# Two layers of attention and experts on one core: row maxima of two heads at a time, and the value products in the middle of a slot

## The chip, the core and the metric

The kernel runs on 1 core of one Trainium2 chip. The metric is the device time of one execution in microseconds (us). TensorE (PE in the profile) multiplies, VectorE (DVE) takes maxima and does element-wise work, ScalarE (ACT) takes exponentials and copies, GpSimd (POOL) prepares weights and issues small DMAs, SyncE (SP) issues the other DMAs. PSUM, into which TensorE writes and from which VectorE and ScalarE read, has 8 banks of 512 float32 columns on each of 128 partitions.

## What is computed

`x` is [2, 512, 144]. Two layers follow each other; both have 16 heads of 9 dimensions:

```python
# layer 0
h   = modulate(ln(x), sh_msa, sc_msa)
q, k, v = split_heads(h @ w_qkv + b_qkv)
attn = softmax(q @ k.T * 9 ** -0.5)
x   = x + g_msa * ((attn @ v) @ w_proj + b_proj)
xn  = modulate(ln(x), sh_mlp, sc_mlp)
cw  = top-2 softmax gates of xn @ w_gate (4 experts)
x   = x + g_mlp * sum_e cw_e * (gelu(xn @ w1_e + b1_e) @ w2_e + b2_e)
# layer 1: the same attention, then one dense layer
x   = x + gate_f * (gelu(modulate(ln(x)) @ w_fc1 + b_fc1) @ w_fc2 + b_fc2)
```

The modulation vectors come from `silu(c) @ w_ada + b_ada`.

## The kernel before, in words

**The order of the work** is one list, `SCHED` (written by `schedule()`), and each engine walks it with a program of its own. Queues between engines are counters (semaphores). `S_AT` and `T_AT` number the fills of two rings of PSUM banks; `fill_s(at)` waits until the fill that used the bank before has been read, and `take(at)` on the reader's side waits until the bank is full.

**Three groups of banks.** `S_BANKS` (3 banks) hold scores with queries on the partitions, for the row maxima, and also the results of the projection, the gate, the experts' second product and the transposed attention output. `T_BANKS` (3 banks) hold scores with keys on the partitions, for the exponentials, and everything else that ScalarE copies out. `O_BANKS` (2 banks) hold the sums of probabilities times values of a group of four heads.

**Attention of one layer** is 32 slots, `("slot", n0, g, k)`: group `g` of four heads (0 to 3 for the first batch row, 4 to 7 for the second) and a quarter `k` of the keys. In this text slot (g,k) is that. In a slot

- TensorE issues, for `k4` from 0 to 3, one S fill (line 1432: a 128x512 tile of scores of a head that comes six units later, only for its maxima) and one T fill (line 1451: scores of this slot's head, with the negated maximum of its query added by two extra rows). The two use different halves of the array's rows. After the four come the four value products of the slot before (`second`, line 1262, 128x512 into 32 partitions of one O bank each).
- VectorE takes the maxima (`TENSOR_REDUCE`, line 1041), one S bank each, into `nmax`. Each pair of heads takes two slots; in the slot after it the maxima are split into two bfloat16 parts (`split_max_first`, line 817, after the first maximum; `split_max_second`, line 821, after the second), TensorE turns them (line 1461), ScalarE copies them to `mT` (line 1219), and a DMA of SP (pairs 0 to 7 of a layer) or POOL (line 656) puts them into two rows of `Qs`. Slots with even `k` do this.
- ScalarE takes the exponentials of the four T banks (line 1212) into `prob`. Where group g-1 is complete, it copies its O bank to `oT` (line 1227) at the end of slot (g,1).
- At the end of slot (g,2) TensorE turns `oT` back into one S bank (line 1469), and VectorE divides by the sums (lines 1066, 1068) into `oN`.

Six `max` stages ahead of the first slot of a layer only fill S banks and take maxima. In the last six slots of a layer there are no S fills. Beside the maxima VectorE works off short steps of other stages (`advance()` takes one, `finish()` all): norms, splits into bfloat16 parts, the split of `oN` (`osplit`). A T fill that needs the rows that a DMA brings waits for `m_in` or `m_pool`. Other stages between slots: `turn` (transposes of the normed rows), `proj`, `gate`, `qkv`. Between the two layers' slots lie layer 0's experts (`fc1`, `fc2`, lines 1388 to 1404).

## Time and profile before

| | |
|---|---|
| median of 3 runs | 416.02 us (413.19 to 417.83) |
| the profiled execution | 412.01 us |
| its span, first to last instruction | 410.2 us |
| TensorE busy | 356.7 us (87%) |
| VectorE busy | 296.0 us (72%) |
| ScalarE busy | 218.2 us (53%) |
| GpSimd busy | 118.0 us (29%) |
| mean granted clock of TensorE | 0.957 of full speed |

The profiled execution took 1.8 us more than its span. All durations and start times below are from this one execution. Start times count from the span's start. A busy share near 1 says that an engine has hardly a gap, not that it is at its peak: matmuls overlap in the records, and their ends are modelled. "Idle before" is the gap on the same engine ahead of a group of instructions, with what ended it.

### The profile page before, as it was taken

To read this page: it belongs to the slowest core of one execution; us is meant where nothing else is said; L and a number is where in the kernel's file an instruction comes from. 1 tells how busy PE (TensorE), PEld (TensorE's weight loads), DVE (VectorE), ACT (ScalarE), POOL (GpSimd) and SP (SyncE) were. 2 spreads that over 40 slices of the span, in tenths; PEclk is the share of its full clock that TensorE was granted. 3 is DMA by queue.
4 is the path that set the end of the run, shared out by engine and by line. 5 is a ranking of instruction groups with operands and counts; after the bars stand their busy time and mean duration, and the time that the engine had idled before them with its cause. 6 is when DMAs were issued, how large, how long until landed. Compare 5 with 4: busy or idle time off the path is not lost.

```text
span 410.2 us, 6370 instructions
## 1 busy us (share of the span) xinstructions
PE 356.7 (87%) x2087; PEld 157.4 (38%) x2087; DVE 296.0 (72%) x839; ACT 218.2 (53%) x441; POOL 118.0 (29%) x218
## 2 busy tenths in 40 slices
PE   8889998887868879999999988769698898888996
PEld 5444332221222233776747535313132222222555
DVE  7971899999879755282697266893979998972733
ACT  2344148887858764315253221336668887786330
POOL 4409995888856100000000011110145221210000
PEclk9899999999989998999999999957789999999999
DMA  7034754379000000000003320000342000000001
GB/s 189 10 84 114 189 115 115 92 222 267 3 1 0 3 0 2 0 2 1 2 0 80 100 82 3 1 0 0 84 118 60 5 3 0 3 1 2 1 2 58
DMA packets 20843, 20.63 MB, mean 50 GB/s; under 512 B 6933, under 2 KB 17674, under 8 KB 20810
## 3 DMA queue, kind: packets, MB, share of 16 engines
q1 hardware_dynamic: 14206, 17.20, 15.4%
q0 software_dynamic: 4960, 2.17, 2.7%
q10 hardware_dynamic: 1644, 0.85, 0.8%
q8 instruction: 17, 0.28, 0.3%
q14 instruction: 16, 0.13, 0.1%
HBM read 15.84 MB, written 4.14 MB: 49 GB/s over the span
## 4 chain that ended last, share of the span: by engine, by line
PE 44%; DVE 31%; POOL 15%; issue 5%; DMA 3%; ACT 2%; DVEq 0%; POOLq 0%
DVE nmax L1041 14%; PE bank L1404 10%; PE bank L1388 8%; PE bank L1262 6%; PE bank L1432 3%; PE bank L1414 3%; DVE hN L787 2%; POOL big L561 2%; PE bank L1391 2%; PE bank L1469 2%; DVE hN L747 2%; POOL big L558 2%; POOL big L565 2%; PE bank L1321 1%; POOL big L580 1%
## 5 line engine op out<-in xcount | busy, mean ns | idle before, releaser
L1041 DVE TENSOR_REDUCE nmax<-bank 128x1 f32<-128x512 f32 x256 | 163.1, 682 | 34.6 <-PE bank L1432 34.0
L1212 ACT ACTIVATE prob<-bank 128x512 f32<-128x512 f32 x256 | 133.8, 600 | 43.2 <-PE bank L1451 37.1
L1432 PE MATMUL bank<-Ks,Qs 54*128 54x512 bf16 x256 | 84.9, 397 | 27.1 <-DVE nmax L1041 23.5
L1451 PE MATMUL bank<-Qs,Ks 56*128 56x512 bf16 x256 | 84.5, 398 | 10.7 <-ACT prob L1212 6.1
L656 POOL DMA_DIRECT2D Qs<-mT x48 | 26.7, 557 | 213.2 <-ACT mT L1219 211.9
L1262 PE MATMUL bank<-prob,Va 128*32 128x512 f32 x512 | 74.2, 656 | 0.1
L1193 ACT ACTIVATE big<-bank 128x512 f32<-128x512 f32 (+1 forms) x46 | 27.5, 597 | 58.7 <-PE bank L1391 58.7
L1432 PEld LDWEIGHTS bank<-Ks,Qs 54*128 54x128 bf16 x256 | 19.7, 94 | 100.7 <-DVE nmax L1041 81.5
L1404 PE MATMUL bank<-w,big 128*128 128x144 f32 (+1 forms) x320 | 43.8, 303 | 0.4 <-DVE nmax L1041 0.4
L1404 PEld LDWEIGHTS bank<-w,big 128*128 128x128 f32 (+1 forms) x320 | 37.5, 189 | 5.8 <-DVE nmax L1041 1.0
L1388 PE MATMUL bank<-hTb,w 128*128 128x512 f32 x72 | 37.1, 595 | 0.0
L1006 DVE SCALAR_TENSOR_TENSOR y<-bank,cw,y 128x144 f32<-128x144 f32 x32 | 11.7, 366 | 29.9 <-PE bank L1404 29.7
L1451 PEld LDWEIGHTS bank<-Qs,Ks 56*128 56x128 bf16 x256 | 19.4, 93 | 27.0 <-ACT prob L1212 14.5
L1219 ACT ACTIVATE mT<-bank 16x128 bf16<-16x128 bf16 x32 | 8.5, 266 | 26.0 <-PE bank L1461 25.8
L1391 PE MATMUL bank<-hSb,wstk 99*128 99x512 bf16 (+1 forms) x46 | 17.5, 380 | 0.0
L1262 PEld LDWEIGHTS bank<-prob,Va 128*32 128x32 f32 x512 | 10.5, 111 | 18.0 <-issue 12.3
L1388 PEld LDWEIGHTS bank<-hTb,w 128*128 128x128 f32 x72 | 13.2, 190 | 10.9 <-ACT big L1193 7.7
L1066 DVE RECIPROCAL rec<-bank 128x16 f32<-128x16 f32 x16 | 4.1, 257 | 13.7 <-PE bank L1469 13.7
L1414 PE MATMUL bank<-wfc,big 128*128 128x144 f32 (+1 forms) x80 | 13.1, 306 | 0.0
L747 DVE SCALAR_TENSOR_TENSOR hN<-x,mv,mod 128x144 f32<-128x144 f32 x32 | 11.8, 377 | 1.7 <-ACT mod L1120 0.8
L1469 PE MATMUL bank<-ident,oT 128*128 128x128 f32 x64 | 10.7, 290 | 1.7 <-DVE oT L1060 1.7
L1414 PEld LDWEIGHTS bank<-wfc,big 128*128 128x128 f32 (+1 forms) x80 | 10.6, 188 | 3.3 <-issue 1.3
(175 smaller groups left out, 445.2 us busy)
## 6 DMA issues: line engine op xcount, KB each, us to landing
qk_parts<-prob SPq DMA_DIRECT2D x8, 192.0 KB
mod<-modulation SPq DMA_DIRECT2D x5, 288.0 KB, 5.0
Ks<-qk_parts SPq DMA_DIRECT2D x12, 108.0 KB
Qs<-qk_parts SPq DMA_DIRECT2D x24, 54.0 KB
Qs<-qk_parts SPq DMA_DIRECT2D x36, 36.0 KB
w<-in_L_cond_w_dram SPq DMA_DIRECT2D x3, 432.0 KB, 6.0
w<-in_L_cond_w_dram SPq DMA_DIRECT2D x4, 288.0 KB, 3.0
qk_parts<-staged SPq DMA_DIRECT2D x4, 192.0 KB
```

Of the source, the lines that this page charges most:

```text
L656: pool.dma_start(Qs[n % B][HALF * q + MROW:HALF * q + SROWS, h // 2, :], mT[MPARTS * NT * q:MPARTS * NT * (q + 1), pair % 2, :])\
L747: ins = V.scalar_tensor_tensor(hN[:, k, :], x[:, b, k, :], mv[:, b, k, 0:1], mod[l][:, b, scale, :], ALU.subtract, ALU.mult)
L1041: V.tensor_reduce(nmax[:, half, q * NT + tile:q * NT + tile + 1], bank[:, :], AX.X, ALU.max, negate=True).then_inc(s_free, 1)
L1193: A.activation(hmid[0:rows, c, :], bank[0:rows, :], ACT.Gelu_apprx_tanh).then_inc(t_free, 1)
L1212: A.activation(probs[:, k % 2, j ^ 1, :], bank[:, :], ACT.Exp, scale=SCALE).then_inc(t_free, 1)
L1262: ins = M.matmul(O_BANKS[gn % 2][OW * j:OW * (j + 1), :], Va[b][:, k, h0 + j, :], probs[:, k % 2, j, :], start=(k == 0), stop=(k == NT - 1 ...
L1388: M.matmul(bank[0:rows, :], w[:, lo:lo + rows], h[:, :], start=True, stop=False)
L1391: M.matmul(bank[0:rows, :], stacked(name, lo, lo + rows), s[:, :], start=False, stop=True)\
L1404: ins = M.matmul(bank[:, 0:C], hmid[r0:r1, c, at], w2[r0:r1, chunk * C:(chunk + 1) * C], start=(c == parts[0][0]), stop=(c == parts[-1][0]))
L1414: ins = M.matmul(bank[:, 0:C], hmid[0:rows, c, k * P:(k + 1) * P], wfc2[0:rows, c, :], start=(c == 0), stop=(c == CH1 - 1))
L1432: M.matmul(bank[:, :], Qs[b][rows, p, tile * P:(tile + 1) * P], Ks[b][rows, p, :], start=True, stop=True).then_inc(s_full, 1)
L1451: M.matmul(bank[:, :], Ks[b][rows, p, k * P:(k + 1) * P], Qs[b][rows, p, :], start=True, stop=True).then_inc(t_full, 1)
```

## The change

1. The PSUM banks are dealt out anew: the S ring has 4 banks, allocated as two pairs of adjacent banks (`S_PAIRS`), the T ring keeps 3, and one bank (`O_BANK`) holds the sums of values where there were two.
2. VectorE takes the maxima of two S banks by one instruction, [128, 2, 512] into 2 numbers of `nmax`, waits until both are full and frees both at its end. There are 4 x 32 = 128 such instructions where there were 256.
3. `gate` and the transposed attention output count as two fills of the S ring, so that pairs stay aligned.
4. In a slot, the value products of the slot before are issued ahead of the third S and T fill (`k4 == 2`) and no longer behind the fourth.
5. With one O bank the first value products of a group wait for the copy of the group before (`o_copied`, `gn`, where it was `gn - 1`). ScalarE's copy of that bank is issued ahead of slot (g,1)'s exponentials and no longer behind them.
6. In a slot that splits maxima both steps stand between its two maxima instructions, with one `advance()` between them.

```diff
     elif kind == "gate":
-        s = 1
+        s = 2
...
     if finishes(stage)[1] == 2:
-        s += 1
+        s += 2
...
-        banks = [ctx.enter_context(nc.psum_tensor(f"bank{i}", [P, 512], F32)) for i in range(8)]
-        S_BANKS, T_BANKS, O_BANKS = banks[0:3], banks[3:6], banks[6:8]
+        S_PAIRS = [ctx.enter_context(nc.psum_tensor(f"pair{i}", [P, 2, 512], F32)) for i in range(2)]
+        S_BANKS = [pair[:, k, :] for pair in S_PAIRS for k in range(2)]
+        banks = [ctx.enter_context(nc.psum_tensor(f"bank{i}", [P, 512], F32)) for i in range(4)]
+        T_BANKS, O_BANK = banks[0:3], banks[3]
...
-                    for k in range(NT):
-                        bank = take(s_at + k)
-                        q, tile = tile_of(u, k)
-                        V.tensor_reduce(nmax[:, half, q * NT + tile:q * NT + tile + 1], bank[:, :], AX.X, ALU.max,
-                                        negate=True).then_inc(s_free, 1)
-                        if k == 0 and not odd and u:
+                    ending = not odd and u
+                    for k in range(2):
+                        dve.wait_ge(s_full, s_at + 2 * (k + 1))
+                        _, tile = tile_of(u, 2 * k)
+                        V.tensor_reduce(both(nmax, half)[:, :, tile], S_PAIRS[(s_at // 2 + k) % 2][:, :, :], AX.X,
+                                        ALU.max, negate=True).then_inc(s_free, 2)
+                        if k == 0 and ending:
                             split_max_first(pair - 1, s_at)
-                        elif k == 1 and not odd and u:
+                            advance()
                             split_max_second(pair - 1)
-                        else:
+                            continue
+                        for _ in range(2):
                             advance()
                             if stage[1] and u < B * NH // 2:
                                 advance()
...
+                g, k = finishes(stage)
+                if k == 1 and kind == "slot":
+                    gn = HG * stage[1] + g
+                    act.wait_ge(p_used, NT * (gn + 1))
+                    if gn >= 2:
+                        act.wait_ge(s_full, turned_back(gn - 2))
+                    A.activation(oT[:, gn % 2, :], O_BANK[:, :], ACT.Copy).then_inc(o_copied, 1)
                 if kind == "slot":
...
-                g, k = finishes(stage)
-                if k == 1 and kind == "slot":
-                    gn = HG * stage[1] + g
-                    act.wait_ge(p_used, NT * (gn + 1))
-                    if gn >= 2:
-                        act.wait_ge(s_full, turned_back(gn - 2))
-                    A.activation(oT[:, gn % 2, :], O_BANKS[gn % 2][:, :], ACT.Copy).then_inc(o_copied, 1)
...
-                if k == 0 and gn >= 2:
-                    pe.wait_ge(o_copied, gn - 1)
+                if k == 0 and gn:
+                    pe.wait_ge(o_copied, gn)
                 pe.wait_ge(t_free, T_AT[WHERE[("slot", n0, g, k)]] + G)
                 for j in range(G):
-                    ins = M.matmul(O_BANKS[gn % 2][OW * j:OW * (j + 1), :], Va[b][:, k, h0 + j, :],
+                    ins = M.matmul(O_BANK[OW * j:OW * (j + 1), :], Va[b][:, k, h0 + j, :],
...
                 for k4 in range(NT):
+                    if kind == "slot" and k4 == 2 and stage[2:] != (0, 0):
+                        _, n0, g, k = stage
+                        second(n0, *((g, k - 1) if k else (g - 1, NT - 1)))
...
-                if kind == "slot" and (g or k):
-                    second(n0, *((g, k - 1) if k else (g - 1, NT - 1)))
```

TensorE's order, before: slot (2,1), from the turn of the maxima to the value products. S fills are `bank<-Ks,Qs`, T fills `bank<-Qs,Ks`, value products `bank<-prob,Va`.

```order
L1461 MATMUL bank<-identb,mpart 16x128 [waits t_free,m_split]
L1432 MATMUL bank<-Ks,Qs 128x512 [waits s_free]
L1451 MATMUL bank<-Qs,Ks 128x512 [waits t_free]
L1432 MATMUL bank<-Ks,Qs 128x512 [waits s_free]
L1451 MATMUL bank<-Qs,Ks 128x512 [waits t_free]
L1432 MATMUL bank<-Ks,Qs 128x512 [waits s_free]
L1451 MATMUL bank<-Qs,Ks 128x512 [waits t_free]
L1432 MATMUL bank<-Ks,Qs 128x512 [waits s_free]
L1451 MATMUL bank<-Qs,Ks 128x512 [waits t_free]
L1262 MATMUL bank<-prob,Va 32x512 [waits t_free]
L1262 MATMUL bank<-prob,Va 32x512 x3
```

The same slot on TensorE, after (S fills are `pair<-Ks,Qs` now):

```order
L1466 MATMUL bank<-identb,mpart 16x128 [waits t_free,m_split]
L1439 MATMUL pair<-Ks,Qs 128x512 [waits s_free]
L1458 MATMUL bank<-Qs,Ks 128x512 [waits t_free]
L1439 MATMUL pair<-Ks,Qs 128x512 [waits s_free]
L1458 MATMUL bank<-Qs,Ks 128x512 [waits t_free]
L1266 MATMUL bank<-prob,Va 32x512 [waits t_free,o_copied]
L1266 MATMUL bank<-prob,Va 32x512 x3
L1439 MATMUL pair<-Ks,Qs 128x512 [waits s_free]
L1458 MATMUL bank<-Qs,Ks 128x512 [waits t_free]
L1439 MATMUL pair<-Ks,Qs 128x512 [waits s_free]
L1458 MATMUL bank<-Qs,Ks 128x512 [waits t_free]
```

The value products stand between two S and T fills each, and those of a group's first slot wait for `o_copied` besides.

ScalarE's order, before: the end of slot (g,0), slot (g,1) and the start of slot (g,2); `mT` is the copy of the turned maxima, `oT` the copy of the O bank.

```order
L1219 ACTIVATE mT<-bank 16x128 [waits t_full,m_in2]
L1212 ACTIVATE prob<-bank 128x512 [waits p_used,t_full]
L1212 ACTIVATE prob<-bank 128x512 [waits t_full] x3
L1227 ACTIVATE oT<-bank 128x512 [waits s_full,p_used]
L1212 ACTIVATE prob<-bank 128x512 [waits p_used,t_full]
```

The same place on ScalarE, after:

```order
L1230 ACTIVATE mT<-bank 16x128 [waits t_full,m_in2]
L1212 ACTIVATE oT<-bank 128x512 [waits s_full,p_used]
L1223 ACTIVATE prob<-bank 128x512 [waits p_used,t_full]
L1223 ACTIVATE prob<-bank 128x512 [waits t_full] x3
L1223 ACTIVATE prob<-bank 128x512 [waits p_used,t_full]
```

The copy to `oT` stands ahead of the four exponentials of slot (g,1), where it stood behind them.

VectorE's order, before: slot (g,2), in which a pair's maxima are split and the group before is divided by its sums.

```order
L817 CAST mpart<-nmax 128x2x4 [waits s_free,t_full]
L1041 TENSOR_REDUCE nmax<-bank 128x1 [waits s_full]
L821 TENSOR_TENSOR mpart<-nmax,mpart 128x2x4 [waits m_first]
L1041 TENSOR_REDUCE nmax<-bank 128x1 [waits s_full] x2
L1066 RECIPROCAL rec<-bank 128x16 [waits s_full]
L1068 TENSOR_TENSOR oN<-bank,rec 128x4x36 [waits dve_step]
```

The same slot on VectorE, after:

```order
L819 CAST mpart<-nmax 128x2x4 [waits s_free,t_full]
L823 TENSOR_TENSOR mpart<-nmax,mpart 128x2x4 [waits m_first]
L1044 TENSOR_REDUCE nmax<-pair 128x2 [waits s_full]
L1070 RECIPROCAL rec<-pair 128x16 [waits s_full]
L1072 TENSOR_TENSOR oN<-pair,rec 128x4x36 [waits dve_step]
```

No maxima lie between the two steps of the split any more; one instruction of two banks follows them where three of one bank stood.

## Rows read from the trace of the kernel before

**Rows 1.** The page's part 5: line, engine, shapes, count, busy us, mean ns, idle us.

```profile
L1041 DVE TENSOR_REDUCE nmax<-bank 128x1 f32<-128x512 f32 x256 | 163.1, 682 | 34.6 <-PE bank L1432 34.0
```

**Rows 2.** Stretches: start:end, length, busy by engine (instructions), clock, DMA share, GB/s.

```profile
66.24:77.54 11.30, 9.78 (x76) 2.63 (x72) 10.96 (x23) 9.36 (x20) 8.23 (x18) 1.00 0.33 89
77.54:88.51 10.97, 9.74 (x76) 2.62 (x72) 10.89 (x23) 9.27 (x19) 9.57 (x18) 1.00 0.54 163
88.51:99.48 10.97, 9.73 (x74) 2.61 (x71) 10.89 (x23) 9.28 (x19) 9.37 (x17) 1.00 1.06 297
99.48:112.42 12.94, 9.78 (x76) 2.64 (x72) 11.04 (x23) 9.34 (x19) 10.65 (x21) 1.00 0.14 45
...
261.34:304.55 43.21, 32.89 (x160) 9.44 (x159) 33.06 (x89) 23.61 (x47) 7.38 (x14) 0.72 0.15 38
...
316.06:327.02 10.96, 9.73 (x76) 2.56 (x72) 10.72 (x23) 9.25 (x19) 3.71 (x7) 1.00 0.08 18
```

**Rows 3.** Timeline of TensorE in slots (3,1) and (3,2), layer 0: start, length.

```profile
92.25 0.39 PE L1432 MATMUL bank<-Ks,Qs 54*128 54x512 bf16 x1 [0.21 <-DVE nmax L1041]
...
92.57 1.06 PE L1262 MATMUL bank<-prob,Va 128*32 128x512 f32 x8
93.57 0.60 PE L1451 MATMUL bank<-Qs,Ks 56*128 56x512 bf16 x2
```

**Rows 4.** Timeline of VectorE in the same slots.

```profile
90.31 4.37 DVE L1041 TENSOR_REDUCE nmax<-bank 128x1 f32<-128x512 f32 x7
94.60 0.43 DVE L817 CAST mpart<-nmax 128x8 bf16<-128x8 f32 x1
94.88 0.68 DVE L1041 TENSOR_REDUCE nmax<-bank 128x1 f32<-128x512 f32 x1
95.48 0.15 DVE L821 TENSOR_TENSOR mpart<-nmax,mpart 128x8 bf16<-128x8 f32 x1
95.55 1.27 DVE L1041 TENSOR_REDUCE nmax<-bank 128x1 f32<-128x512 f32 x2
...
97.42 2.48 DVE L1041 TENSOR_REDUCE nmax<-bank 128x1 f32<-128x512 f32 x4
```

**Rows 5.** Timeline of ScalarE in the same slots.

```profile
91.22 0.27 ACT L1219 ACTIVATE mT<-bank 16x128 bf16<-16x128 bf16 x1 [0.20 <-PE bank L1461]
...
93.41 0.63 ACT L1227 ACTIVATE oT<-bank 128x512 f32<-128x512 f32 x1
94.02 2.06 ACT L1212 ACTIVATE prob<-bank 128x512 f32<-128x512 f32 x4
```

**Rows 6.** VectorE: two copies out of PSUM by size (512 and 16 columns).

```profile
376.36 0.69 DVE L1060 COPY oT<-bank 128x512 f32<-128x512 f32 x1 [3.02 <-PE bank L1262]
...
151.58 0.17 DVE L956 COPY lg<-bank 128x16 f32<-128x16 f32 x1 [0.36 <-PE bank L1373]
```

**Rows 7.** Timeline of TensorE and ScalarE in slots (6,3) to (7,1), layer 0, no S fills.

```profile
141.13 0.62 PE L1451 MATMUL bank<-Qs,Ks 56*128 56x512 bf16 x3
142.21 0.39 PE L1451 MATMUL bank<-Qs,Ks 56*128 56x512 bf16 x1 [0.46 <-ACT prob L1212]
142.53 1.06 PE L1262 MATMUL bank<-prob,Va 128*32 128x512 f32 x8
143.52 0.60 PE L1451 MATMUL bank<-Qs,Ks 56*128 56x512 bf16 x3
...
141.56 2.06 ACT L1212 ACTIVATE prob<-bank 128x512 f32<-128x512 f32 x4 [0.32 <-PE bank L1451]
```

**Rows 8.** POOL's and TensorE's timeline around slot (4,0), layer 0.

```profile
99.09 1.14 POOL L656 DMA_DIRECT2D Qs<-mT  x2 [0.29 <-POOL wstk L583]
...
102.43 0.39 PE L1451 MATMUL bank<-Qs,Ks 56*128 56x512 bf16 x2 [2.09 <-DMA Qs<-mT]
```

**Rows 9.** TensorE in slot (5,0), layer 0, while VectorE splits `oN`.

```profile
115.84 0.61 PE L1432 MATMUL bank<-Ks,Qs 54*128 54x512 bf16 x1 [2.48 <-DVE nmax L1041]
...
116.38 1.93 PE L1262 MATMUL bank<-prob,Va 128*32 128x512 f32 x8
```

More of the change, by code:

```diff
@@ L955, in _ @@
                     bank = take(s_at)
-                    V.tensor_copy(lg[:, :, :], bank[:, 0:NT * E].rearrange("p (t e) -> p t e", e=E)).then_inc(s_free, 1)
-                    dve.wait_ge(s_free, s_at + 1)
+                    V.tensor_copy(lg[:, :, :], bank[:, 0:NT * E].rearrange("p (t e) -> p t e", e=E)).then_inc(s_free, 2)
+                    dve.wait_ge(s_free, s_at + 2)
                     me = lg[:, :, :].unsqueeze(3).to_broadcast([P, NT, E, E])
@@ L1068, in _ @@
                     V.tensor_tensor(dst, o[:, :, :, 0:HD], rec[:, :, :].unsqueeze(3).to_broadcast([P, NT, G, HD]),
[L1069 to L1070 removed]
+                                    ALU.mult).then_inc(s_free, 2)
+                    dve.wait_ge(s_free, at + 2)
         @block.scalar
@@ L1466, in _ @@
                     pe.wait_ge(o_copied, gn + 1)
-                    bank = fill_s(S_AT[i + 1] - 1)
+                    bank = fill_s(S_AT[i + 1] - 2)
                     for q in range(NT):
                         ins = M.transpose(bank[:, q * P:(q + 1) * P], oT[:, gn % 2, q * P:(q + 1) * P], ident[:, :])
-                    ins.then_inc(s_full, 1)
+                    ins.then_inc(s_full, 2)
 def kernel(**inputs):
```

8 lines of the change are left out of this document (3 added, 5 removed).

## The prediction, made before the changed kernel ran

> **What bounds the kernel now.** I read the page's costliest groups first, then stretches of about one group of four slots, then the timelines of the three engines. The largest group on VectorE is the row maxima: 256 of 682 ns, 163 us [rows 1]. In a full group (slots (g,0) to (g,3)) VectorE is busy for 10.89 of 10.97 us in layer 0 and for 10.72 of 10.96 in layer 1, TensorE for 9.74, ScalarE for 9.27 [rows 2]. So VectorE sets the pace of such a group, with TensorE close behind it: the fourth S fill waits for the first maxima of its slot (idle 0.21), the value products follow, and behind them the next slot [rows 3]. Where there are no S fills, another loop sets the pace: 1.00 for the value products (142.53 to 143.52), then T fills; the fourth T fill waits for the first exponential (idle 0.46), and the slot takes 143.52 - 141.13 = 2.39 us [rows 7].
>
> **The maxima of two banks.** One of 512 columns starts (4.37 - 0.68) / 6 = 0.61 us after the other in a row of seven, and (2.48 - 0.68) / 3 = 0.60 in a row of four [rows 4]; I take 0.60. What 512 more columns cost is not shown for this operation; copies out of PSUM of 512 and 16 columns take 0.69 and 0.17, so 1.05 ns a column, 0.54 for 512 [rows 6]. A double one takes 0.68 + 0.54 = 1.22 and starts the next after 0.60 + 0.54 = 1.14. That saves 2 x 0.60 - 1.14 = 0.06 us a pair, 8 x 0.06 = 0.5 a group, 128 x 0.06 = 7.7 in all, as long as VectorE sets the pace. From both sides: 0.60 + 0.60 = 1.20 to the next saves nothing (the dearer end; a two-bank pattern might cost that), 2 x 0.68 - 1.22 = 0.14 a pair is the most.
> The Trainium skill ("VectorE: DVE Perf Modes", section on the fixed extra latency per instruction) gives an instruction from PSUM a fixed 120 cycles at 0.96 GHz beside its columns and advises large tiles. An estimate by it would be 128 x 0.125 = 16 us saved. The starts 0.60 us apart in rows 4 show that most of the fixed part is hidden already between neighbours, and I go by them.
>
> **The split of the maxima.** Before, the copy adds 94.88 - 94.60 = 0.28 and the subtraction 95.55 - 95.48 = 0.07 [rows 4], with maxima between them that hide how long the subtraction waits for the copy. Now it waits in the open. I take 0.37 together, and 0.6 (0.43 of the copy and 0.15 of the subtraction, rows 4) as the dear end.
>
> **Value products in the middle of a slot: the loop that they close.** The third T fill of slot i now stands behind the value products of slot i-1, and the value products of slot i wait for slot i's fourth exponential. Followed round: value products 1.00 (92.57 to 93.57, rows 3); T fill to its exponential 94.02 - 93.57 = 0.45 [rows 3, 5]; third exponential to fourth (2.06 - 0.60) / 3 = 0.49; the fourth 0.60; to the next instruction of TensorE 0.05 (141.56 + 0.60 to 142.21) [rows 7]. Sum 1.00 + 0.45 + 0.49 + 0.60 + 0.05 = **2.59 us a slot**. The loop before had T fills 0, 1 and 2 issued ahead of ScalarE's work, so that it was 2.39 where VectorE did not hold it. This is no count of work: ScalarE has only two T banks full while TensorE does the value products, 0.98 us of exponentials, and then waits 0.45 for the third.
>
> **The first slot of a group.** Ahead of slot (g,1)'s exponentials ScalarE now copies the O bank, and the products of slot (g,0) wait for it, since there is one bank. After the fourth exponential begins: 0.49 to the next start, 0.16 for the copy of the turned maxima (my estimate: it ends 0.27 after its start [rows 5], and the next starts before its end, as after the larger copies), 0.63 for `oT` [rows 5], 0.05. That is 1.33 where 0.60 + 0.05 = 0.65 stood: 2.59 + 0.67 = **3.26** from products to products.
>
> **The third slot.** From the products of slot (g,0): value products 1.00, one fill 0.22 (four in a row from 141.13 take about that each, rows 7), fill to maxima 0.43, then double maxima of (g,1) 1.14, first of (g,2) 1.14, split 0.37, second 1.22, 0.06 to TensorE, whose next S fill stands in the same order as the T fills and products behind it, 0.45 for two fills each. Sum 1.00 + 0.22 + 0.43 + 1.14 + 1.14 + 0.37 + 1.22 + 0.06 + 0.45 = **6.03** for two slots (2 x 2.59 = 5.18 would be the T loop). A whole group: 3.26 + 6.03 + 2.59 = **11.88 us, where it was 10.97**: 0.91 more, although VectorE has 0.5 less to do.
>
> **The sum, against the profiled execution (412.0; its span 410.2).**
> - Layer 0, groups 1 to 3: 3 x 11.88 = 35.6 for 33.2 (11.30 + 10.97 + 10.97): +2.4 [rows 2]. Group 0, with no copy yet and a DMA wait at its start: +0.3.
> - Group 4 took 12.94 [rows 2], since T fill 3 waited 2.09 for a DMA that POOL issues at 99.09, behind its own weights [rows 8]. POOL's time hardly depends on the slots; in slots that come 2.7 later the wait is gone: 11.88 - 12.94 = -1.1.
> - Group 5, with the split of `oN` and two transposes: TensorE idled 2.48 us for the maxima and came back slow, 1.93 for products of 1.06 [rows 9, 3]. With four S banks it fills all it has and does the products under that split: -0.1, its gain eaten by the order behind.
> - Groups 6 and 7 and their tail: slots without maxima go from 2.39 to 2.59, but `proj`, `turn` and `gate` now lie between the fourth T fill and the products, in a gap of 2.59 - 1.00 - 0.45 = 1.1 us where TensorE has nothing else: -0.5.
> Together +1.0 in layer 0.
> - Max stages between expert products (two with a split): there the turn waits for the subtraction, and the expert products stand behind the turn. The subtraction began 0.60 + 0.28 + 0.60 = 1.48 after the first maxima [rows 4]; now 1.14 + 0.28 after them, and they begin one fill (0.22) later, since they need two banks: 1.64. With what the other four stages wait for the second bank I take 0.1 each over six stages: +0.6.
> - 261.34 to 304.55, where clock and VectorE's norms set the time (33.06 of 43.21 busy, clock 0.72, rows 2): 0.
> - Layer 1: slot (1,3) -0.8 (its products move into the next slot's middle), group 2 +0.4, groups 3 and 4 2 x 0.92 = +1.8, group 5 +0.9 (its split of `oN` is short, little is hidden), groups 6 and 7 +0.8: together +3.1.
> Sum 1.0 + 0.6 + 3.1 = **+4.7**, so 416.7 for a profiled execution like this one. The median of the runs shown is 416.02, 4.0 above the profiled one; the runs lie from 413.19 to 417.83. On the median: 416.0 + 4.7 = **420.7 us**. Bounds: the maxima's price (0 to 0.14 a pair, here -0.3 to +1 us, since they lie in the third slot's chain only), the split (0.23 more in some 14 slots, +3), and the hidden parts of groups 4 to 7 (-3 to +3): 416 to 427.
>
> **Rivals.**
> - *VectorE goes on setting the pace.* For it: 10.89 busy of 10.97 [rows 2]. Against it: the loop of 2.59 needs only that the semaphores mean what the order shows. If ScalarE ran ahead enough, a group would be 10.97 - 0.5 = 10.5, some eight full groups 4 us less, with the max stages 412: **412**, faster or level.
> - *The loop is there, but slack elsewhere eats it.* POOL's and DMA's times [rows 8], the expert products and the stretch at clock 0.72 don't move with slots. If layer 1 behaves as I take layer 0, twice +1.0 less what the max stages gain: +1, **417**.
> - *The clock falls.* TensorE would be busy 9.74 of 11.88, 0.82. After the idle 2.48 us its products took 1.93 for 1.06 [rows 9]; the stretch at clock 0.72 had it busy for 0.76 of the time [rows 2]. Against it: slots (6,3) to (7,1) run at the fast pace, products 1.06, with gaps as long [rows 7]. If the slots of one layer ran at the lower level, 0.87 more a slot for the products alone in some 12 slots: +10, **430**.
> The Trainium skill ("TensorE: Matmul & The Clock Gate", "Part 1: The HAM clock gate") says that a busy array runs at 2.4 GHz and an idle one falls to 1.2; by it the short gaps of this loop are harmless, and the rows agree.
>
> **How the numbers follow.** Chances: my forecast 0.50, VectorE's pace 0.14, slack 0.26, clock 0.10. Faster by over 1% (under 411.9) 0.13, most of the first rival's; slower by over 1% (over 420.2) 0.49: over half of the forecast's, the clock's, a little of slack; within 1% 0.38. One per cent is about what a measurement of this kernel can tell from no change. The range reaches from the first rival's 412, a little under it, to short of the clock's 430: 411 to 428.
>
> **What would show it.** Products of a plain slot 2.59 apart; ScalarE's gap behind the second exponential of each slot, ended by T fills, 0.5 us; products of (g,0) started by `oT`'s end; a full group 11.9 long with VectorE busy for 10.4 of it; double maxima of 1.22. I am wrong if a full group stays at 11 or less, if the third exponential follows the second without a gap, or if most of the change in time lies outside the slots.

## The result, and the profile after

Five runs of the changed kernel took 419.98 to 422.43 us, median **420.44 us**; five of the kernel before, on the same chip, 413.19 to 417.83, median 415.38. The ratio is 1.0137, 95% interval [1.0097, 1.0177]: slower by 1.0% to 1.8%, by 5.1 us on the medians. Here and below medians are of all executions, ratios of those in the chip's faster state alone, and of e1_products_last, which was profiled in the slower one (span 416.7), only distances in layer 1 at a granted clock of 1.00 are used. The execution profiled took 420.44 us, its span 418.4. Against the profiled execution before (412.0, span 410.2) that is 8.2 us of span. The kernel before varies more from run to run, and its profiled execution was 3.4 us under its median, so part of these 8.2 is spread.

From the page of the changed kernel, parts 1, 4 and 5:

```profile
PE 355.6 (85%) x2087; PEld 155.0 (37%) x2087; DVE 291.9 (70%) x711; ACT 216.8 (52%) x441; POOL 118.4 (28%) x218
...
PE 53%; DVE 23%; issue 10%; ACT 8%; DMA 4%; SPq 1%; DVEq 0%; ACTq 0%
...
L1044 DVE TENSOR_REDUCE nmax<-pair 128x2 f32<-128x1024 f32 x128 | 152.8, 1221 | 51.9 <-PE pair L1439 51.6
L1223 ACT ACTIVATE prob<-bank 128x512 f32<-128x512 f32 x256 | 135.7, 597 | 63.9 <-PE bank L1458 57.7
```

and of the kernel before, parts 4 and 5:

```profile
PE 44%; DVE 31%; POOL 15%; issue 5%; DMA 3%; ACT 2%; DVEq 0%; POOLq 0%
...
L1212 ACT ACTIVATE prob<-bank 128x512 f32<-128x512 f32 x256 | 133.8, 600 | 43.2 <-PE bank L1451 37.1
```

The maxima cost less than in [rows 1]: 128 of 1221 ns, 152.8 us for 163.1. But VectorE now stands idle ahead of them for 51.9 us instead of 34.6, and ScalarE waits 57.7 us for T fills (L1458) ahead of exponentials, where it waited 37.1. On the chain of work that ended last (part 4) VectorE's share fell from 31% to 23% and TensorE's rose from 44% to 53%. The saving went into waits.

Stretches of the changed kernel; columns as in [rows 2]: slots (2,0) to (2,3) of layer 0, and slots (3,0) to (3,3) of layer 1.

```profile
81.07:93.39 12.32, 10.25 (x74) 2.58 (x71) 11.02 (x14) 9.22 (x20) 9.39 (x17) 1.00 0.51 146
319.24:331.17 11.93, 10.66 (x74) 2.66 (x72) 10.40 (x14) 9.09 (x20) 4.20 (x8) 1.00 0.09 20
```

The full group that took 10.96 with VectorE busy for 10.72 [rows 2] takes 11.93 with VectorE busy for 10.40. It has less to do and takes longer, at the full granted clock. The timeline of TensorE and ScalarE in that group of layer 1 shows why: first a line each of its first slot, then its plain slots (a group's second and fourth).

```profile
323.45 1.06 PE L1266 MATMUL bank<-prob,Va 128*32 128x512 f32 x8 [0.22 <-ACT oT L1212]
...
329.04 0.39 PE L1439 MATMUL pair<-Ks,Qs 54*128 54x512 bf16 x1 [0.38 <-DVE nmax L1044]
...
329.58 1.06 PE L1266 MATMUL bank<-prob,Va 128*32 128x512 f32 x8
330.58 0.39 PE L1439 MATMUL pair<-Ks,Qs 54*128 54x512 bf16 x1
330.58 0.60 PE L1458 MATMUL bank<-Qs,Ks 56*128 56x512 bf16 x2
...
332.17 1.06 PE L1266 MATMUL bank<-prob,Va 128*32 128x512 f32 x8
...
322.83 0.57 ACT L1212 ACTIVATE oT<-bank 128x512 f32<-128x512 f32 x1
...
329.50 1.08 ACT L1223 ACTIVATE prob<-bank 128x512 f32<-128x512 f32 x2 [0.78 <-PE bank L1458]
331.03 2.07 ACT L1223 ACTIVATE prob<-bank 128x512 f32<-128x512 f32 x4 [0.45 <-PE bank L1458]
333.63 0.60 ACT L1223 ACTIVATE prob<-bank 128x512 f32<-128x512 f32 x1 [0.53 <-PE bank L1458]
```

Read it as a ring. The products start at 329.58; the T fill behind them at 330.58; its exponential, the third of the slot, at 331.03, after ScalarE has waited 0.45 for it; the fourth starts 0.48 later and ends at 331.51 + 0.60 = 332.11; the next products start at 332.17. That is 332.17 - 329.58 = **2.59 us**, and from products to products of a plain slot it is 2.59 again and again, in both layers, where it was 2.49 (2.52 to 2.57 in the first slot of a group). The first line of each engine shows the group's first slot: its products start at 323.45, 0.05 after the copy to `oT` ends (322.83 + 0.57).

The timeline of VectorE over a third slot and what stands around it, layer 1 and then layer 0:

```profile
325.17 2.36 DVE L1044 TENSOR_REDUCE nmax<-pair 128x2 f32<-128x1024 f32 x2 [0.85 <-PE pair L1439]
327.44 0.16 DVE L819 CAST mpart<-nmax 128x8 bf16<-128x8 f32 x1
327.63 0.17 DVE L823 TENSOR_TENSOR mpart<-nmax,mpart 128x8 bf16<-128x8 f32 x1
327.76 1.23 DVE L1044 TENSOR_REDUCE nmax<-pair 128x2 f32<-128x1024 f32 x1
328.90 0.25 DVE L1070 RECIPROCAL rec<-pair 128x16 f32<-128x16 f32 x1
329.25 0.31 DVE L1072 TENSOR_TENSOR oN<-pair,rec 128x144 f32<-128x144 f32 x1
...
87.19 2.36 DVE L1044 TENSOR_REDUCE nmax<-pair 128x2 f32<-128x1024 f32 x2 [0.61 <-PE pair L1439]
89.46 0.40 DVE L819 CAST mpart<-nmax 128x8 bf16<-128x8 f32 x1
89.90 0.17 DVE L823 TENSOR_TENSOR mpart<-nmax,mpart 128x8 bf16<-128x8 f32 x1
89.98 1.22 DVE L1044 TENSOR_REDUCE nmax<-pair 128x2 f32<-128x1024 f32 x1
```

Two double maxima are 2.36 long, so the second starts 2.36 - 1.22 = 1.14 after the first. The split costs 327.76 - 327.44 = 0.32 in layer 1 and 89.98 - 89.46 = 0.52 in layer 0, where the copy of 8 columns takes 0.40 for 0.16. POOL is busy for 9.39 us of that layer-0 group and for 4.20 of the layer-1 group (the stretches above). Of layer 0's third slots the one of group 4 has the longest split, 114.64 - 113.82 = 0.82:

```profile
113.82 0.71 DVE L819 CAST mpart<-nmax 128x8 bf16<-128x8 f32 x1
...
114.64 1.22 DVE L1044 TENSOR_REDUCE nmax<-pair 128x2 f32<-128x1024 f32 x1
```

At the start of layer 0's slots TensorE's timeline reads:

```profile
56.28 0.61 PE L1458 MATMUL bank<-Qs,Ks 56*128 56x512 bf16 x2 [2.75 <-issue]
...
58.45 0.61 PE L1458 MATMUL bank<-Qs,Ks 56*128 56x512 bf16 x2 [1.13 <-DMA Qs<-mT]
...
60.77 1.93 PE L1266 MATMUL bank<-prob,Va 128*32 128x512 f32 x8
```

and the stretches 56.00 to 58.90 and 58.90 to 62.50:

```profile
56.00:58.90 2.90, 1.49 (x7) 0.29 (x7) 1.47 (x3) 1.09 (x2) 2.90 (x7) 0.54 0.54 99
58.90:62.50 3.60, 3.60 (x16) 0.61 (x13) 2.45 (x3) 2.31 (x5) 3.60 (x8) 0.50 0.39 85
```

TensorE idled for 2.75 us ahead of slot (0,0), and for 1.13 more until the DMA of the maxima's rows landed. The granted clock is then 0.54 and 0.50, its 1.2 GHz level, and the products take 1.93 for 1.06.

Where the time went, in us, cut at the first T fill of a group. "Lead" is from the first S fill of a layer to its first T fill; the last stretch of layer 0 ends at the start of its last products, and "between the layers" goes from there to layer 1's first S fill:

| stretch | before | after | difference |
|---|---|---|---|
| start to the first S fill | 38.86 | 37.34 | -1.5 |
| lead, layer 0 | 16.75 | 18.95 | +2.2 |
| group 0 | 10.63 | 12.51 | +1.9 |
| groups 1 to 3 | 33.24 | 36.73 | +3.5 |
| group 4 | 12.93 | 12.53 | -0.4 |
| group 5 | 16.70 | 17.73 | +1.0 |
| groups 6 and 7, tail | 26.35 | 25.74 | -0.6 |
| between the layers | 78.98 | 78.47 | -0.5 |
| lead, layer 1 | 26.89 | 25.20 | -1.7 |
| groups 0 and 1, layer 1 | 43.20 | 42.51 | -0.7 |
| group 2 | 11.52 | 11.55 | 0.0 |
| groups 3 and 4 | 21.90 | 23.85 | +1.9 |
| group 5 | 13.29 | 15.50 | +2.2 |
| groups 6 and 7, tail, to the end | 58.99 | 59.77 | +0.8 |

### The profile page after: what moved, and what is told of

It is laid out like the page before. It is cut to its first block, busy times and chain, and to the rows that moved or that the text cites. A ratio compares the mean times of both kernels' runs of the same rounds, so it can differ in the third digit from the quotient of the medians.

```text
span 418.4 us, 6373 instructions
## 1 busy us (share of the span) xinstructions
PE 355.6 (85%) x2087; PEld 155.0 (37%) x2087; DVE 291.9 (70%) x711; ACT 216.8 (52%) x441; POOL 118.4 (28%) x218
## 3 DMA queue, kind: packets, MB, share of 16 engines
q0 software_dynamic: 4960, 2.17, 3.3%
## 4 chain that ended last, share of the span: by engine, by line
PE 53%; DVE 23%; issue 10%; ACT 8%; DMA 4%; SPq 1%; DVEq 0%; ACTq 0%
PE bank L1266 12%; PE pair L1408 10%; DVE nmax L1044 9%; PE bank L1392 8%; PE pair L1439 6%; ACT prob L1223 5%; PE bank L1458 4%; PE pair L1418 3%; PE bank L1395 2%; ACT oT L1212 2%; DMA Qs<-mT 2%; DVE hN L749 1%; PE bank L1325 1%; DVE hN L789 1%; DVE mpart L819 1%
## 5 line engine op out<-in xcount | busy, mean ns | idle before, releaser
L1044 DVE TENSOR_REDUCE nmax<-pair 128x2 f32<-128x1024 f32 x128 | 152.8, 1221 | 51.9 <-PE pair L1439 51.6
L1223 ACT ACTIVATE prob<-bank 128x512 f32<-128x512 f32 x256 | 135.7, 597 | 63.9 <-PE bank L1458 57.7
L1458 PE MATMUL bank<-Qs,Ks 56*128 56x512 bf16 x256 | 81.3, 403 | 6.8 <-issue 2.8
L1439 PE MATMUL pair<-Ks,Qs 54*128 54x512 bf16 x256 | 75.4, 401 | 10.6 <-DVE nmax L1044 9.8
L1408 PE MATMUL pair<-w,big 128*128 128x144 f32 (+1 forms) x320 | 43.8, 303 | 1.9 <-DVE nmax L1044 1.9
L1439 PEld LDWEIGHTS pair<-Ks,Qs 54*128 54x128 bf16 x256 | 16.7, 95 | 77.3 <-DVE nmax L1044 49.5
L1408 PEld LDWEIGHTS pair<-w,big 128*128 128x128 f32 (+1 forms) x320 | 37.5, 189 | 7.3 <-DVE nmax L1044 2.4
L1008 DVE SCALAR_TENSOR_TENSOR y<-pair,cw,y 128x144 f32<-128x144 f32 x32 | 11.7, 366 | 29.8 <-PE pair L1408 29.6
L1458 PEld LDWEIGHTS bank<-Qs,Ks 56*128 56x128 bf16 x256 | 17.3, 95 | 37.0 <-ACT prob L1223 25.7
L1466 PE MATMUL bank<-identb,mpart 128*16 128x128 bf16 x32 | 7.3, 227 | 18.2 <-DVE mpart L823 17.9
L1418 PE MATMUL pair<-wfc,big 128*128 128x144 f32 (+1 forms) x80 | 13.1, 306 | 0.0
L1474 PE MATMUL pair<-ident,oT 128*128 128x128 f32 x64 | 11.0, 296 | 1.7 <-DVE oT L1064 1.7
```

Source lines behind the costliest of these rows:

```text
L1044: V.tensor_reduce(both(nmax, half)[:, :, tile], S_PAIRS[(s_at // 2 + k) % 2][:, :, :], AX.X, ALU.max, negate=True).then_inc(s_free, 2)
L1223: A.activation(probs[:, k % 2, j ^ 1, :], bank[:, :], ACT.Exp, scale=SCALE).then_inc(t_free, 1)
L1408: ins = M.matmul(bank[:, 0:C], hmid[r0:r1, c, at], w2[r0:r1, chunk * C:(chunk + 1) * C], start=(c == parts[0][0]), stop=(c == parts[-1][0]))
L1418: ins = M.matmul(bank[:, 0:C], hmid[0:rows, c, k * P:(k + 1) * P], wfc2[0:rows, c, :], start=(c == 0), stop=(c == CH1 - 1))
L1439: M.matmul(bank[:, :], Qs[b][rows, p, tile * P:(tile + 1) * P], Ks[b][rows, p, :], start=True, stop=True).then_inc(s_full, 1)
L1458: M.matmul(bank[:, :], Ks[b][rows, p, k * P:(k + 1) * P], Qs[b][rows, p, :], start=True, stop=True).then_inc(t_full, 1)
```

## Experiments

The table after them has all times. "Products" are the value products. Distances are from products to products in full groups of layer 1: of a plain slot, (g,1) or (g,3); of slot (g,0), whose products wait for the copy of the O bank where there is only one; and of the third slot, (g,2), with the split. The ratios are to runs of the kernel before made beside each set of kernels (medians 414.04, 413.41 and 413.84, and 415.38 beside the changed kernel), so across sets ratios compare better than microseconds.

**1. The two halves of the change, taken apart.** Four kernels. The changed one with the products at the slot's end, where they were:

```diff
-                    if kind == "slot" and k4 == 2 and stage[2:] != (0, 0):
-                        _, n0, g, k = stage
-                        second(n0, *((g, k - 1) if k else (g - 1, NT - 1)))
...
+                if kind == "slot" and (g or k):
+                    second(n0, *((g, k - 1) if k else (g - 1, NT - 1)))
```

> The changed kernel with one thing undone: the value products stand behind a slot's fourth fills again, as before; double maxima, four S banks, one O bank and the early copy to oT stay. Theory A (the loop from value products over the third T fill and two exponentials back to the products costs the time): T fills 0 to 2 are issued ahead of ScalarE's work again, products of a plain slot lie 2.3 to 2.5 us apart instead of 2.59, a full group falls from 11.9 to 10.8 or 10.9 us, and with some ten groups' worth of slots the run is 2% to 2.5% faster than the changed kernel: 410 to 413 us, ratio to the kernel before 0.985 to 0.995. Theory B (double maxima that wait for two banks, or the single O bank, cost the time wherever the products stand): groups stay at 11.5 or more and the run at 418 us or more, ratio above 1.005.

The changed one with single maxima:

```diff
-                        dve.wait_ge(s_full, s_at + 2 * (k + 1))
-                        _, tile = tile_of(u, 2 * k)
-                        V.tensor_reduce(both(nmax, half)[:, :, tile], S_PAIRS[(s_at // 2 + k) % 2][:, :, :], AX.X,
-                                        ALU.max, negate=True).then_inc(s_free, 2)
+                        for j in range(2):
+                            bank = take(s_at + 2 * k + j)
+                            q, tile = tile_of(u, 2 * k + j)
+                            V.tensor_reduce(nmax[:, half, q * NT + tile:q * NT + tile + 1], bank[:, :], AX.X, ALU.max,
+                                            negate=True).then_inc(s_free, 1)
```

> The changed kernel, products in the middle, with two maxima of one bank in place of each double one; four S banks, one O bank. Theory A: plain slots stay at 2.59 us from products to products, since that loop holds no maxima; only the third slot's chain (3.53 us in the changed kernel) gets shorter, by about 0.4, because a bank comes free 0.6 us after its fill was read and not 1.22: a full group of 11.4 to 11.6, the run 1% faster than the changed kernel, 415 to 418. Theory B (the pairs are what the change gains, the rest is neutral): VectorE has 0.5 us more to do in a group and the run is 0.5% to 1% slower than the changed kernel, 422 to 425.

Both of these edits, so that only the banks, ScalarE's order and the place of the split are left of the change (its "run before it" is the one with the products at the end):

> As the run before it in this list (products last, four S banks, one O bank), but with two maxima of one bank in place of each double one. It tells what the double maxima bring by themselves in the order that suits them. Theory A: a full group is bound by VectorE and the third slot's chain, and the double maxima bring 0 to 0.5 us a group, since VectorE saves 0.06 us a pair: this run is 0 to 1% slower than the one with double maxima, 411 to 416 us. Theory B (waiting for two banks costs more than the saved 0.06 us): this run is faster than the one with double maxima by 1% or more.

And the kernel before with nothing but the products moved to the middle (the first diff the other way round):

> The kernel before with one thing of the change: the value products ahead of the third fills. Single maxima, three S banks, two O banks, copy to oT late. Theory A: slots without S fills go from 2.39 to 2.59 us; in full groups the products of (g,0) no longer wait for the copy to oT, the loop of 2.59 and the maxima together give 11.1 to 11.3 where it was 10.97: 1 to 3 us slower than before in all, ratio 1.002 to 1.008. Theory B (the place of the products is neutral, the time is lost by pairs and by the single O bank): no change, ratio 0.997 to 1.002, and plain slots at 2.5 or less.

Plain slots are 2.59 in both kernels with the products in the middle, one of them with the old banks and the old maxima, and 2.42 in both with the products at the end. So the ring is made by the place of the products alone.

On the changed banks a full group of layer 1 takes 11.93 with the products in the middle and 11.08 at the end with pairs, 11.56 and 10.80 with singles: the middle costs 0.76 to 0.85 us a group, the pair 0.28 to 0.37, and the kernel with neither is the fastest of the four, 0.9952 [0.991, 0.9995] of the kernel before. On the banks of before the middle costs less, 11.19 for 10.95: plain slots go from 2.49 to 2.59 and the first from 2.54 to 2.91, but the third falls from 3.43 to 3.09. With the products in the middle the (g,0) slot is 2.91 on the banks and in the orders of before and 3.21 on those of the change (singles in both): the new banks, the earlier copy and the moved split together cost 0.30 there. They were not taken apart; the trace of the changed kernel names the copy as what these products wait for. With the products at the end the same parts gain 0.15 a group (10.80 for 10.95).

In whole times the kernel before with its products moved is level with it (1.0021 [0.9972, 1.0071]), as is the changed one with its products moved back (1.0012 [0.9959, 1.0066]). The latter's distances are near what was expected (a group of 10.8 to 10.9), its whole time is not: 415.12 for 410 to 413. For the single maxima with the products at the end theory A had the sign wrong: they measure 0.6% faster than the pairs (0.9952 for 1.0012, intervals that overlap), less than theory B's 1%, with groups 0.28 us shorter. Between the two kernels with the products in the middle the whole times show no difference (1.0131 for 1.0137), though theory A's group of 11.4 to 11.6 came.

**2. Where the pair costs.** The changed kernel with single maxima in the units whose first maxima are followed by a split (the `for j in range(2)` loop above under `if ending:`, the pair under `else:`).

> The changed kernel with single maxima only in each group's third slot (the slot whose first two maxima are followed by the split of the group before's maxima); the plain slots keep the paired maxima. Theory A (the pair costs only where another step of VectorE stands behind it: the third slot's chain, split, turn and copy): the full groups of layer 1 take 11.5 to 11.6 us, as with single maxima everywhere, instead of 11.93, the third slot 3.2 and the plain slots 2.59; the whole kernel 0 to 4 us faster than the changed kernel's 420.4, so about 417 to 420. Rival B (the pair delays every slot by its later first end): a full group stays over 11.8 us. Beside the kernel before the ratio is 1.005 to 1.013.

The full groups took 11.79, between the two expectations and next to rival B's, and the third slot 3.40; the plain slots stayed at 2.59. The single maxima there recover 0.13 of the 0.36 that singles everywhere do. The rest lies in the pair that comes ahead of that slot. It cannot start on one fill: with singles everywhere the third slot's row of maxima begins 323.49 - 323.51, thus 0.02 us ahead of the slot's T fill, with pairs 325.17 - 324.90 = 0.27 behind it, and in this run, where that first pair is still one, 324.86 - 324.60 = 0.26 behind. VectorE then has no pause until the slot's end, so 0.29 late at the start is late at the end. From the timeline of VectorE with singles in the third only, and with single maxima everywhere:

```profile
324.86 1.23 DVE L1051 TENSOR_REDUCE nmax<-pair 128x2 f32<-128x1024 f32 x1 [0.77 <-PE pair L1446]
...
323.49 2.48 DVE L1045 TENSOR_REDUCE nmax<-pair 128x1 f32<-128x512 f32 x4 [0.64 <-PE pair L1440]
325.89 0.16 DVE L819 CAST mpart<-nmax 128x8 bf16<-128x8 f32 x1
```

With singles everywhere the four maxima, with 0.12 more work than two pairs, still end earlier in the slot: the split starts 2.38 after the slot's T fill, for 327.44 - 324.90 = 2.54. So neither theory holds as it was put. The time is lost in the third slot's chain and in no plain slot, as theory A has it, but most of it (0.23 of 0.36) comes from the pair ahead of that slot, which theory A left out and whose later start rival B named. In whole time the kernel gained nothing that this run shows (419.94 us, 1.0208 of the kernel before for 1.0137).

**3. The start of layer 0.** In the changed kernel TensorE was given products that nothing reads, so that it does not idle for the transfers:

```diff
+                        if (n0, g, k) == (0, 0, 0) and k4 % 2 == 0:
+                            bank = fill_t(t_at + k4)
+                            for _ in range(6 if k4 else 12):
+                                M.matmul(bank[:, 0:2 * P], identb[:, :], ident[:, :].bitcast(BF16), start=True, stop=True)
```

> The changed kernel with idle-filling products (12 of 256 columns ahead of the first fill of slot (0,0) of layer 0, 6 ahead of its third), which write nothing that is read, so that TensorE is not idle while it waits for the rows of the maxima to land. Theory C (group 0 of layer 0 loses 1.9 us against before because the idle time there takes the granted clock to its lower level, at which the products take 1.93 us instead of 1.06): the clock stays at the higher level in 56 to 62, group 0 takes 11.2 to 11.8 us instead of 12.5, the kernel 0.7 to 1.3 us less. Rival D (the landing of the transfers bounds it, and the clock is beside it): group 0 stays at 12.3 or more.

> Single maxima and the products of values at the slot's end, on the changed kernel's banks (four for scores, one output bank), with the same idle-filling products at the start of layer 0's slots. It beat the kernel before by 0.5% without them, with a group 0 of 13.2 us against 10.6. Theory C: with the clock kept, group 0 takes 11.5 to 12.2 us, the whole kernel 409 to 410.5, ratio 0.990 to 0.993. Rival D: group 0 stays at 13.0 or more and the ratio at 0.995.

TensorE's timeline in the first of the two:

```profile
55.14 1.48 PE L1452 MATMUL bank<-ident,identb 128*128 128x256 bf16 x12
56.83 0.40 PE L1462 MATMUL bank<-Qs,Ks 56*128 56x512 bf16 x2 [0.20 <-issue]
...
59.02 0.39 PE L1462 MATMUL bank<-Qs,Ks 56*128 56x512 bf16 x2 [0.81 <-DMA Qs<-mT]
...
60.90 1.06 PE L1266 MATMUL bank<-prob,Va 128*32 128x512 f32 x8
```

and the stretch 57 to 62, which had a clock of 0.50 to 0.54 without them:

```profile
57.00:62.00 5.00, 4.19 (x28) 1.26 (x26) 3.74 (x5) 3.26 (x7) 5.00 (x11) 1.00 0.47 106
```

The transfers land no earlier (the third T fill starts at 59.02 for 58.45, and 2.19 after the first one for 2.17), but the clock stays at 1.00, the products take 1.06, and group 0 takes 11.02 for 12.51, below what theory C expected; with single maxima and the products at the end 10.04 for 13.18. So rival D falls: the clock, not the transfer, made group 0 long. The low clock was not particular to the changed kernel. Without such products it stood in part of group 0 in the seven other kernels too, in the kernel before with nothing but its products moved as well (0.50 from 59.2 to 62.6, group 0 12.22), and only in the kernel before was it 1.00 there.

The whole times don't show the gain. The changed kernel took 418.94 us, but 1.0177 [1.0119, 1.0234] of the kernel before beside it, where it had 1.0137; its profiled execution lost 2.5 us between the layers (80.95 for 78.47). The other took 408.78, 0.993 [0.9887, 0.9972] for 0.9952 [0.991, 0.9995]: the right way, with intervals that overlap.

**4. The products one fill later.** If the ring of 2.59 is understood, a kernel with `k4 == 3` instead of `k4 == 2` in the changed line should be foreseen.

> The changed kernel with the products of values ahead of the fourth pair of fills instead of the third: one fill of values' scores is left behind them instead of two. Theory A (mid-slot products close a loop of ScalarE's exponentials, TensorE's products and the fills that the next exponentials wait for, and the more of the fills stand behind the products the sooner they are late): a plain slot with S fills takes 2.6 to 2.75 us, a full group of layer 1 11.9 to 12.3, and the slots without S fills 2.40 to 2.50 instead of 2.56; the kernel 419 to 423. Rival E (what counts is only how early the products free their buffers, so nearer the end is nearer to the kernel with the products at the end): a full group of 11.5 us or less, and the kernel near 417.

It was not: 431.65 us, 1.0491 [1.0441, 1.054], plain slots 3.09, groups of layer 1 13.03. The direction was theory A's, the size far over it. Another ring closed. TensorE and VectorE in that kernel's slots of layer 1:

```profile
333.51 0.39 PE L1439 MATMUL pair<-Ks,Qs 54*128 54x512 bf16 x1 [0.28 <-DVE nmax L1044]
333.83 1.06 PE L1266 MATMUL bank<-prob,Va 128*32 128x512 f32 x8
334.82 0.39 PE L1439 MATMUL pair<-Ks,Qs 54*128 54x512 bf16 x1
...
336.60 0.39 PE L1439 MATMUL pair<-Ks,Qs 54*128 54x512 bf16 x1 [0.95 <-DVE nmax L1044]
336.92 1.07 PE L1266 MATMUL bank<-prob,Va 128*32 128x512 f32 x8
```

```profile
335.32 2.36 DVE L1044 TENSOR_REDUCE nmax<-pair 128x2 f32<-128x1024 f32 x2 [0.74 <-PE pair L1439]
```

The products stand between the third and the fourth S fill, which one double maximum takes together. The fourth fill starts at 334.82; the maximum of the two at 335.32; it ends at 335.32 + 1.22 = 336.54; only then is the third fill's bank free, at 336.60; the products follow at 336.92, and the fourth fill 1.00 later: 3.09 to 3.10 us a slot. If that is the ring, single maxima should break it:

> Products of values ahead of the fourth pair of fills, as in the run that took 431.65 us with 3.09 us for every plain slot, but with single maxima. Theory F (there the paired maximum needs the third and the fourth fill, and the products stand between the two: fourth fill, maximum 1.22, third fill of the next slot, products 1.0, fourth fill close a ring of 3.09 us through VectorE): with single maxima the ring is gone, a plain slot takes 2.40 to 2.55 us, a full group of layer 1 10.7 to 11.4, the kernel 409 to 416. Rival G (the place of the products alone makes the slot long, by ScalarE's exponentials): the plain slots stay over 2.9 us and the kernel over 425.

Plain slots 2.42 and 2.50, full groups of layer 1 10.97, and 411.38 us (0.9979 [0.9931, 1.0027]). Theory F holds and rival G falls. The run also bounds theory A: with the products ahead of the fourth fill the third T fill no longer waits behind them, and the ring of 2.59 is gone.

**5. The best of the parts.** Single maxima, products at the end in slots with S fills and ahead of the fourth T fill in those without, with the idle-filling products:

```diff
+                    if kind == "slot" and k4 == 3 and u is None:
+                        _, n0, g, k = stage
+                        second(n0, *((g, k - 1) if k else (g - 1, NT - 1)))
...
-                if kind == "slot" and (g or k):
+                if kind == "slot" and u is not None and (g or k):
```

> The kernel that ran in 408.78 us (single maxima, products at the slot's end, idle-filling products at the start of layer 0's slots), with the products ahead of the fourth fill in the slots that have no S fills. There the paced work is ScalarE's, four exponentials of 0.48 to 0.49 us each, and with the products at the end the slots took 2.4 to 3.9 us. If the early products let the next fills through, groups 6 and 7 of each layer take 0.5 to 1.5 us less and the kernel 407 to 408.5, ratio 0.987 to 0.993; if those slots are bounded by the projections' and the exponentials' own times, no change within 0.5 us.

408.47 us, 0.9905 [0.9866, 0.9945] of the kernel before. From group 6 to the last products it took 25.44 and 23.76 for 26.03 and 24.28 without the second place: 0.5 to 0.6 less a layer, at the lower end of what was expected, and too little to tell in the medians (408.47 and 408.78).

| kernel | maxima, products, output banks | us | ratio to before | plain | (g,0) | third | group, layer 1 |
|---|---|---|---|---|---|---|---|
| before | singles, end, 2 | 415.38 | 1 | 2.49 | 2.54 | 3.43 | 10.95 |
| changed | pairs, middle, 1 | 420.44 | 1.0137 [1.0097, 1.0177] | 2.59 | 3.20 | 3.53 | 11.93 |
| e1_products_last | pairs, end, 1 | 415.12 | 1.0012 [0.9959, 1.0066] | 2.42 | 2.82 | 3.41 | 11.08 |
| e3_single_maxima | singles, middle, 1 | 416.99 | 1.0131 [1.0048, 1.0213] | 2.59 | 3.21 | 3.17 | 11.56 |
| e8_single_products_last | singles, end, 1 | 410.72 | 0.9952 [0.991, 0.9995] | 2.42 | 2.89 | 3.05 | 10.80 |
| e2_before_products_mid | singles, middle, 2 | 413.62 | 1.0021 [0.9972, 1.0071] | 2.59 | 2.91 | 3.09 | 11.19 |
| e7_single_in_third | singles in the third only, middle, 1 | 419.94 | 1.0208 [1.0161, 1.0255] | 2.59 | 3.21 | 3.40 | 11.79 |
| e6_warm_start | changed, TensorE kept busy at the start | 418.94 | 1.0177 [1.0119, 1.0234] | 2.59 | 3.21 | 3.53 | 11.92 |
| e10_best_warm | singles, end, 1, kept busy | 408.78 | 0.993 [0.9887, 0.9972] | 2.42 | 2.89 | 3.05 | 10.81 |
| e4_before_last | pairs, ahead of the 4th fill, 1 | 431.65 | 1.0491 [1.0441, 1.054] | 3.09 | 3.09 | 3.67 | 13.03 |
| e11_single_before_last | singles, ahead of the 4th fill, 1 | 411.38 | 0.9979 [0.9931, 1.0027] | 2.42 | 2.73 | 3.32 | 10.97 |
| e12_mixed_warm | singles, by kind of slot, 1, kept busy | 408.47 | 0.9905 [0.9866, 0.9945] | 2.42 | 2.89 | 3.05 | 10.81 |

## Why the prediction came out, and where it did not

The mechanism that the prediction rests on, the ring, came as described. That the total came within 0.3 us (420.7 for 420.44) is luck. The terms sum to +4.7 us, and the two profiled executions differ by 8.2; the medians differ by 5.1, and the one of before stood at 415.38 with five runs, not at the 416.02 that the forecast was added to. By place, the terms missed in both directions: layer 0's slots +5.4 for +1.0, layer 1's +4.2 for +3.1, everything outside the slots -1.5 for +0.6. The kernel before was profiled in an execution 3.4 us under its median.

- *The ring of 2.59.* Right, step by step, and shown by taking it out: every kernel with the products ahead of the third fill has it, none without. What it costs depends on the rest: 0.24 us a group on the banks of before, 0.76 to 0.85 on the changed ones.
- *Double maxima of 1.22, 1.14 to the next start.* Right to the hundredth. The gain of 0.06 a pair exists and is worth nothing, since VectorE no longer sets the pace of a plain slot. The maxima's price was bounded at 1 us, as a matter of their length in the third slots' chain; but there the pair costs 0.28 to 0.37 a group over singles, since it starts one fill later, and that is 2.2 to 3.0 us over eight full groups (an estimate from layer 1's groups).
- *The first slot, 3.26.* Measured 3.20, and its products started by the end of the copy to `oT`, as forecast; the copy took 0.57 for 0.63. Of the 0.61 over a plain slot, 0.30 comes with the new banks and places.
- *The third slot, 3.44, and the group, 11.88.* 3.53 and 11.93 in layer 1; in layer 0 3.73 to 3.75 and 12.1 to 12.3. The mis-sized step in layer 0 is the split, taken at 0.37 with 0.6 as its dear end: it took 0.52, so that groups 1 to 3 lost 3.5 us, not 2.4. In layer 1 it took 0.32, under the forecast; there the two slots took 6.12 for 6.03, since the first maximum began 1.72 after the products of (g,0) (325.17 - 323.45) for 1.65, and the products 0.54 after the S fill (329.58 - 329.04) for 0.45.
- *Group 0, "+0.3".* Wrong: +1.9. The step that failed is that the start was taken with its DMA wait alone. TensorE had idled 2.75 us ahead of the slots, the clock fell, and experiment 3 gives 1.5 us back by the clock alone, which leaves 0.4. The low clock had been a rival for the slots of a whole layer; it came true for part of group 0 and of the two groups 5.
- *Start and lead of layer 0.* They had no term: -1.5 and +2.2, +0.7 up to the first T fill. Over all twelve kernels that fill comes between 53.4 and 57.2 us, so the 0.7 can't be told from spread.
- *Group 4, -1.1.* Measured -0.4: the DMA wait is gone, but its split took 0.82 for 0.37, and the group 12.5 for 11.88.
- *Group 5 of layer 0, -0.1.* Measured +1.0. Four S banks did not outweigh the order behind the split of `oN`: TensorE waited 2.32 for the split of the maxima and 1.14 for `oT`, and then two rounds of products ran at the low clock, 1.94 and 1.70, where one of 1.93 had [rows 9].

```profile
122.98 0.22 PE L1466 MATMUL bank<-identb,mpart 128*16 128x128 bf16 x1 [2.32 <-DVE mpart L823]
...
126.29 1.94 PE L1266 MATMUL bank<-prob,Va 128*32 128x512 f32 x8 [1.14 <-ACT oT L1212]
...
130.01 1.70 PE L1266 MATMUL bank<-prob,Va 128*32 128x512 f32 x8
```

- *Group 5 of layer 1, +0.9.* Measured +2.2. TensorE's timeline shows the turn of the maxima at 347.15 after 1.45 idle for the split that waits behind VectorE's split of `oN`, the products at 349.68 after 0.58 more for `oT`, and then 1.88 for products of 1.06: the price of a low clock, 0.8 us, on top.

```profile
347.15 0.22 PE L1466 MATMUL bank<-identb,mpart 128*16 128x128 bf16 x1 [1.45 <-DVE mpart L823]
...
349.68 1.88 PE L1266 MATMUL bank<-prob,Va 128*32 128x512 f32 x8 [0.58 <-ACT oT L1212]
```

- *Max stages, +0.6.* The sign was wrong: the lead of layer 1 became 1.7 shorter. The prediction looked at the split and the turn and left out the bank count. Before, the fourth S fill of such a stage waited for a bank; with four it does not. TensorE's timeline between two of the expert layer's pieces, changed kernel, the four fills in a row; and before, with the wait:

```profile
239.98 0.61 PE L1439 MATMUL pair<-Ks,Qs 54*128 54x512 bf16 x4
```

```profile
235.69 0.39 PE L1432 MATMUL bank<-Ks,Qs 54*128 54x512 bf16 x1 [0.64 <-DVE nmax L1041]
```

  All kernels with four S banks have it (25.17 to 25.44, or 23.99), and neither of the two with three (26.89).
- *Groups 3 and 4 of layer 1, groups 6 and 7 of both.* +1.9, -0.6 and +0.8 for +1.8, -0.5 and +0.8: right. Group 2 of layer 1 was taken at +0.4 and stayed level. Groups 0 and 1 came to -0.7 for -0.8, but not where forecast: group 0 went from 24.57 to 23.84, and group 1, which holds slot (1,3), stayed at 18.64 and 18.66.
- *The rivals.* VectorE's pace does not bound a plain slot (2.59, whatever the maxima). "Slack elsewhere" was half true: 1.7 us came back in layer 1's lead and 0.5 between the layers, and about as much was lost up to the end of layer 0's group 0 (-1.5, +2.2 and +1.9).

On the pair's gain the Trainium skill ("VectorE: DVE Perf Modes", the section on the fixed extra latency per instruction) led to an estimate of 16 us. The runs show 0.06 us a pair between neighbours, and no gain in whole times (pairs 1.0012 for singles' 0.9952, and 1.0137 for 1.0131); the measurement decides, and it goes against the estimate.

The profile names nothing as the end of the 2.75 us of idle time at 56.28. TensorE's program waits there for the rows of the first pair, and the trace's last landing on their semaphore is at 56.19: 8.3 us after SyncE began to issue them, for 5.4 before (49.51 to 54.88). SyncE's timeline, changed kernel and before:

```profile
47.89 1.34 SPq L539 DMA_DIRECT2D Qs<-mT  x2
```

```profile
49.51 1.33 SPq L537 DMA_DIRECT2D Qs<-mT  x2
```

What stays open: why these rows landed later. Whether the split in the open can be hidden again with pairs was not tried.

## What to carry to other kernels

When an instruction is moved earlier in an in-order queue, follow the ring round: what stands behind it, which engine that feeds, and whether the moved instruction waits for that engine. Eight products in the middle of a slot cost more than any one instruction shows, and where one instruction takes two producers' outputs (a pair of banks), nothing slow should stand between the two. Fewer and larger instructions on the busiest engine brought nothing here, since they could not start as soon as the small ones did.
